# Routed expert results added into token-ordered sums by accumulating DMAs instead of being gathered back

## The edit

VectorE multiplies each slot's result by the weight of its token as it copies it from PSUM. The weights come with the gathered rows: the token rows in DRAM grow from 256 to 272 numbers, the last 16 being the token's weight for each expert, and VectorE picks the column of the slot's expert. GpSimd then adds the slot into a sum in DRAM with an accumulating indirect DMA, even slots into one sum, odd slots into another; a scatter waits for the previous one into the same sum, and is issued 8 slots behind the gathers. Empty rows go to a spare block of 128 rows. The first sum starts as the residual, the second as half the shared expert's output. At the end of the layer SyncE loads both sums in 8 chunks and VectorE adds them. `SC_LAG` is 8 and `XW` is 272. Left out of the diff below are constants, semaphore names and buffer offsets.

```diff
@@ -68,8 +71,9 @@
             return ctx.enter_context(nc.semaphore(name))
 
 
-        xn_dram = nc.dram_tensor("xn_scratch", (N, D), f32, kind="Internal").ap()
-        ys_dram = nc.dram_tensor("ys_scratch", (NS * P, D), f32, kind="Internal").ap()
+        xn_dram = nc.dram_tensor("xn_scratch", (N, XW), f32, kind="Internal").ap()
+        acc = [[nc.dram_tensor(f"sum_{f}_{b}", (N + P, D), f32, kind="Internal").ap() for b in range(2)]
+               for f in range(2)]
 
 
         w_base = -(-nc.sbuf_base // 32) * 32
...
@@ -132,6 +137,8 @@
         hii = r0(480, 544).bitcast(i32)
         lof = r0(544, 608)
         hif = r0(608, 672)
+        wsl = r0(1024, 1024 + NS)
+        scidx = r0(1024 + NS, 1024 + 2 * NS).bitcast(i32)
         rawlg = r1(0, 256)
         gsum = r1(0, 256)
         gexc = r1(256, 512)
...
@@ -300,16 +306,21 @@
 
             def xn_out(f, t):
                 sp.wait_ge(s_xn, f * NT + t + 1)
-                sp.dma_start(xn_dram[t * P:(t + 1) * P, :], xg[t % UN]).then_inc(s_xw[t % UN], 16)
-
-            def y_out(f, i, c):
-                j = i * UN + c
-                sp.wait_ge(s_yo, f * STEPS + NT + j + 1)
-                sp.dma_start(ys_dram[ds(j * P, P), :], yb[c % 2]).then_inc(s_yw[c % 2], 16)
+                sp.dma_start(xn_dram[t * P:(t + 1) * P, 0:D], xg[t % UN][:, 0:D]).then_inc(s_xw[t % UN], 16)
+
+            def shared_out(f, t):
+                sp.wait_ge(s_yo, f * STEPS + t + 1)
+                sp.dma_start(acc[f][1][t * P:(t + 1) * P, :], xres[:, t, :]).then_inc(s_ai[1], 16)
+
+            def rows(dram, t, n):
+                return dram[t * P:(t + n) * P, :].rearrange("(t p) d -> p t d", p=P)
 
             for f in range(2):
                 if f == 1:
-                    sp.wait_ge(m_s["res"], NMC)
+                    for c in range(NMC):
+                        sp.wait_ge(m_s["res"], c + 1)
+                        sp.dma_start(rows(acc[1][0], c * MT, MT), xres[:, c * MT:(c + 1) * MT, :]
+                                     ).then_inc(s_ai[0], 16)
                 for t in range(NT):
                     xn_out(f, t)
                     if f == 0 and t in LOADS_AFTER:
@@ -318,24 +329,30 @@
                     load_experts(len(LOADS_AFTER))
                 for e in range(MAMBA_E, NE - 1):
                     load_late(e)
+                sp.wait_ge(s_wd, f + 1)
+                sp.dma_start(xn_dram.rearrange("(t p) d -> p t d", p=P)[:, :, D:XW], lg[:, :, :]).then_inc(s_ww, 16)
+                if f == 0:
+                    sp.dma_start(acc[0][0][0:N, :], x_d).then_inc(s_ai[0], 16)
+                for t in range(4):
+                    shared_out(f, t)
                 sp.wait_ge(s_ht, f * STEPS + 8)
                 load_late(NE - 1)
+                for t in range(4, NT):
+                    shared_out(f, t)
                 if f == 0:
                     sp.wait_ge(s_rt, 1)
                     sp.wait_ge(s_yo, NT)
                     sp.dma_start(stage[0][:, 0:1024], wm_d[:, 0:1024]).then_inc(s_wm, 16)
                     sp.dma_start(stage[1][:, 0:512], wm_d[:, 1024:MW]).then_inc(s_wm, 16)
-                with sp.Fori(0, NS // UN) as i:
-                    for k in range(UN):
-                        y_out(f, i, k)
-            o_v = out_d.rearrange("(t p) d -> p t d", p=P)
-            with sp.Fori(0, NT // 2) as i:
                 for b in range(2):
-                    t = i * 2 + b
-
-                    sp.wait_ge(s_cd, NT * TOPK + i * 2 * TOPK + 2 * (TOPK - 1) + b + 1)
-                    sp.dma_start(o_v[:, ds(t, 1), :], xres[:, ds(t, 1), :]).then_inc(s_out, 16)
-            sp.wait_ge(s_out, 16 * NT)
+                    sp.wait_ge(s_sc[b], 16 * (NS // 2) * (f + 1))
+                for c in range(NMC):
+                    sp.dma_start(xres[:, c * MT:(c + 1) * MT, :], rows(acc[f][0], c * MT, MT)).then_inc(s_cg[c], 16)
+                    sp.dma_start(cg[c], rows(acc[f][1], c * MT, MT)).then_inc(s_cg[c], 16)
+            for c in range(NMC):
+                sp.wait_ge(s_cd, NMC + c + 1)
+                sp.dma_start(rows(out_d, c * MT, MT), xres[:, c * MT:(c + 1) * MT, :]).then_inc(s_out, 16)
+            sp.wait_ge(s_out, 16 * NMC)
 
 
         @block.gpsimd
...
@@ -373,20 +390,22 @@
             def gather(f, j):
 
                 if j >= UN:
-                    pool.wait_ge(s_xt, f * STEPS + NT + j - UN + 1)
+                    pool.wait_ge(s_xlo, f * STEPS + NT + j - UN + 1)
                 pool.indirect_dma_start(xg[j % UN], None, xn_dram,
                                         bass.IndirectOffsetOnAxis(ap=tokidx[:, j:j + 1], axis=0)
                                         ).then_inc(s_g[j % UN], 16)
 
-            def combine(f, t):
-
-                if t >= 4:
-                    pool.wait_ge(s_cd, term(f, t - 4, TOPK - 1))
-                for q in range(TOPK):
-                    n = t * TOPK + q
-                    pool.indirect_dma_start(cg[t % 4][:, q, :], None, ys_dram,
-                                            bass.IndirectOffsetOnAxis(ap=si[:, n:n + 1], axis=0)
-                                            ).then_inc(s_cg[t % 4], 16)
+            def scatter(f, j):
+
+                pool.wait_ge(s_yo, f * STEPS + NT + j + 1)
+                if j >= 2:
+                    pool.wait_ge(s_sc[j % 2], 16 * (f * (NS // 2) + j // 2))
+                elif j == 0:
+                    pool.wait_ge(s_ai[0], 16 * (1 + f * NMC))
+                else:
+                    pool.wait_ge(s_ai[1], 16 * NT * (f + 1))
+                pool.indirect_dma_start(acc[f][j % 2], bass.IndirectOffsetOnAxis(ap=scidx[:, j:j + 1], axis=0),
+                                        yb[j % 4], None, compute_op=ALU.add).then_inc(s_sc[j % 2], 16)
 
             for f in range(2):
                 for t in range(NT):
@@ -405,15 +424,15 @@
                 pool.wait_ge(s_rt, f + 1)
                 for k in range(UN):
                     pool.wait_ge(s_xw[k], 16 * (NT // UN) * (f + 1))
-                for j in range(NS):
-                    gather(f, j)
-                for b in range(2):
-                    pool.wait_ge(s_yw[b], 16 * (NS // 2) * (f + 1))
-                for t in range(NT):
-                    combine(f, t)
-                    if f == 0 and t == 0:
-                        for n in range(len(M_PARTS)):
-                            mamba_low(n)
+                pool.wait_ge(s_ww, 16 * (f + 1))
+                for j in range(NS + SC_LAG):
+                    if j < NS:
+                        gather(f, j)
+                    if j >= SC_LAG:
+                        scatter(f, j - SC_LAG)
+                if f == 0:
+                    for n in range(len(M_PARTS)):
+                        mamba_low(n)
 
 
         @block.scalar
...
@@ -665,10 +684,19 @@
                 dve.scalar_tensor_tensor(nmr[:, tt], mv[:, tt, 0], -1.0, rstd[:, tt], ALU.mult, ALU.mult
                                          ).then_inc(s_nm, 1)
 
+            d_reg = [dve.alloc_register(f"slot_expert{k}") for k in range(UN)]
+
+            def dve_experts(i, c):
+
+                if c % UN == 0:
+                    dve.reg_load(d_reg, te[0:1, ds(i * UN + c, UN)])
+
             def dve_x(base):
                 def stage(i, c):
                     b = c % 2
+                    e = dve.snap(d_reg[c % UN], min_val=0, max_val=NE - 1)
                     dve.wait_ge(s_xhi, base + i * UN + c + 1)
+                    dve.tensor_copy(wsl[:, ds(i * UN + c, 1)], xg[c % UN][:, ds(e + D, 1)])
                     dve.tensor_tensor(xT[b][1], p_xT[b][:, 0:DC * P], xT[b][0].bitcast(f32),
                                       ALU.subtract).then_inc(s_xlo, 1)
                 return stage
@@ -690,12 +718,12 @@
 
             def dve_slot_out(f, base):
                 def stage(i, c):
-                    b = c % 2
                     dve.wait_ge(s_y, base + i * UN + c + 1)
-                    if not (isinstance(i, int) and i * UN + c < 2):
-
-                        dve.wait_ge(s_yw[b], 16 * (f * (NS // 2) + i * (UN // 2) + c // 2))
-                    dve.tensor_copy(yb[b], p_y[b][:, 0:D]).then_inc(s_yo, 1)
+                    if not (isinstance(i, int) and i * UN + c < 4):
+
+                        dve.wait_ge(s_sc[c % 2], 16 * (f * (NS // 2) + i * (UN // 2) + c // 2 - 1))
+                    dve.tensor_scalar(yb[c % 4], p_y[c % 2][:, 0:D], wsl[:, ds(i * UN + c, 1)], None, ALU.mult
+                                      ).then_inc(s_yo, 1)
                 return stage
 
             def xs_low(f, t):
...
@@ -725,8 +753,9 @@
                 t = n - 4
                 if 0 <= t < NT:
                     dve.wait_ge(s_y, base + t + 1)
-                    dve.scalar_tensor_tensor(xres[:, t, :], p_yS[t % 2][:, 0:D], 0.5, xres[:, t, :], ALU.mult, ALU.add
-                                             ).then_inc(s_yo, 1)
+                    if f == 1 and t == 0:
+                        dve.wait_ge(s_ai[0], 16 * (1 + NMC))
```

(86 more changed lines are left out.)

## What the kernel has to compute

```python
x = x + 0.5 * ffn(layernorm(x))
x = x + attn(layernorm(x))        # 4 sequences of 512 tokens
x = x + 0.5 * ffn(layernorm(x))

def ffn(x):                        # 16 experts, 4 per token, H = 176
    scores = sigmoid(x @ gate_w.T) + gate_b
    weights, indices = top_k(scores, 4)
    weights = weights / weights.sum(-1, keepdims=True)
    shared_out = silu(x @ w1_shared) * (x @ w3_shared) @ w2_shared
    routed_out = sum(weights[k] * expert_out(indices[k]) for k in range(4))
    # expert_out(e) = silu((x @ w1[e]) * (x @ w3[e])) @ w2[e]
    return shared_out + routed_out

def attn(x):                       # elementwise scan over time
    xp = x @ W_in.T
    a = exp(-softplus(xp @ W_dt.T + b_dt) * exp(log_A))
    y[t] = a[t] * y[t-1] + xp[t]
    return y @ W_out.T
```

## Where the time went without the edit

| | us |
|---|---|
| median of 3 runs | 768.63 (767.54 to 769.99) |
| the profiled execution: its time | 769.58 |
| its span in the trace | 767.7 |
| TensorE busy (matmul) | 516.6 |
| VectorE busy | 500.6 |
| GpSimd busy | 349.3 |

### Profiler output for the unedited kernel

One profiled execution on the slowest core, in us unless ns is written; L12 is line 12 of the kernel. 1 busy time (PEld: TensorE's weight loads), 2 busy tenths in 40 slices (PEclk: granted clock), 3 DMA queues, 4 the chain that ended last, 5 costly groups with the idle time before them and its releaser, 6 DMA issues.

```text
span 767.7 us, 14476 instructions
## 1 busy us (share of the span) xinstructions
PE 516.6 (67%) x3538; PEld 494.3 (64%) x3539; DVE 500.6 (65%) x1345; ACT 343.5 (45%) x985; POOL 349.3 (46%) x359
## 2 busy tenths in 40 slices
PE   2923669999999990356663936699999999910000
PEld 1913659999999980355562925699999999900000
DVE  4589966777777762578866479757777777713333
ACT  2863425555555551256554525345555555500000
POOL 3494434444444407777400402254444444147774
PEclk9965569999999995677776867789999999965555
DMA  8940023444444432333200410034434434324443
GB/s 244 318 122 0 29 75 104 123 125 123 124 123 123 121 91 75 99 101 104 69 1 0 146 50 29 8 104 125 123 123 124 123 123 121 94 85 128 132 132 98
DMA packets 51435, 79.88 MB, mean 104 GB/s; under 512 B 8469, under 2 KB 37397, under 8 KB 51405
## 3 DMA queue, kind: packets, MB, share of 16 engines
q0 software_dynamic: 13824, 37.77, 17.9%
q1 hardware_dynamic: 37581, 41.75, 16.5%
HBM read 52.22 MB, written 27.26 MB: 104 GB/s over the span
## 4 chain that ended last, share of the span: by engine, by line
PE 50%; issue 18%; POOL 17%; DVE 9%; DMA 3%; ACT 2%; POOLq 0%; DVEq 0%; SPq 0%; ACTq 0%
PE bank L984 40%; POOL w_routed L387 14%; PE bank L1006 5%; PE bank L1040 4%; DMA ys_scratch<-ring_f 1%; PE bank L1049 1%; DVE xres L828 1%; POOL w_routed L344 1%; DMA ring_f<-xn_scratch,tokidx 1%; DVE ring_f L807 1%; DVE stage L752 1%; DMA w_routed<-ys_scratch,si 1%; DVE ring_f L809 1%; DVE stage L749 1%; DVE ring_f L754 1%
## 5 line engine op out<-in xcount | busy, mean ns | idle before, releaser
L984 PE MATMUL bank<-w_routed,ring_r 88*128 (+2 forms) x2016 | 336.0, 317 | 19.9 <-DVE ring_r L954 19.3
L984 PEld LDWEIGHTS bank<-w_routed,ring_r 88*128 88x128 f32 (+1 forms) x2016 | 301.7, 196 | 23.9 <-DVE ring_r L954 21.4
L377 POOL DMA_INDIRECT ring_f<-xn_scratch,tokidx x160 | 152.0, 950 | 177.9 <-PE bank L1006 172.7
L387 POOL DMA_INDIRECT w_routed<-ys_scratch,si x128 | 125.5, 980 | 74.7 <-issue 37.6
L828 DVE SCALAR_TENSOR_TENSOR xres<-w_routed,wk,xres 128x256 f32<-128x256 f32 (+1 forms) x128 | 54.7, 492 | 78.1 <-DMA w_routed<-ys_scratch,si 78.1
L688 DVE TENSOR_TENSOR ring_f<-bank,ring_f 128x176 f32<-128x176 f32 x160 | 54.6, 341 | 55.2 <-ACT ring_f L461 55.1
L984 PE MATMUL bank<-w_shared,ring_r 128*128 128x368 f32 (+1 forms) x384 | 83.5, 368 | 9.1 <-POOL w_shared L397 7.3
L680 DVE TENSOR_TENSOR ring_r<-bank,ring_r 88x256 fp32r<-88x256 f32 x160 | 67.3, 421 | 33.3 <-ACT ring_r L453 28.4
L461 ACT ACTIVATE ring_f<-bank 128x176 f32<-128x176 f32 x160 | 50.8, 317 | 79.5 <-PE bank L984 79.1
L344 POOL TENSOR_TENSOR w_routed<-raw_routed,w_routed 88x512 fp32r<-88x512 f32 (+1 forms) x31 | 48.4, 1587 | 82.4 <-ACT w_routed L434 82.4
L467 ACT ACTIVATE ring_f<-ring_f 128x176 f32<-128x176 f32 x160 | 56.1, 351 | 65.1 <-DVE ring_f L688 65.1
(11 more groups left out here) (119 smaller groups left out, 531.4 us busy)
## 6 DMA issues: line engine op xcount, KB each, us to landing
ys_scratch<-ring_f SPq DMA_DIRECT2D x160, 128.0 KB, 1.7
raw_routed<-in_w13r SPq DMA_DIRECT2D x6, 704.0 KB
xn_scratch<-ring_f SPq DMA_DIRECT2D x32, 128.0 KB, 2.6
raw_routed<-in_w13r SPq DMA_DIRECT2D x8, 352.0 KB
ring_f<-xn_scratch,tokidx POOLq DMA_INDIRECT x160
raw_routed<-in_w2r SPq DMA_DIRECT2D x6, 352.0 KB
xres<-in_x_in SPq DMA_DIRECT2D x4, 512.0 KB, 5.8
w_routed<-ys_scratch,si POOLq DMA_INDIRECT x128, 2.7
```

The source lines that it names most:

```text
L377: pool.indirect_dma_start(xg[j % UN], None, xn_dram, bass.IndirectOffsetOnAxis(ap=tokidx[:, j:j + 1], axis=0)).then_inc(s_g[j % UN], 16)
L387: pool.indirect_dma_start(cg[t % 4][:, q, :], None, ys_dram, bass.IndirectOffsetOnAxis(ap=si[:, n:n + 1], axis=0)).then_inc(s_cg[t % 4], 16)
L984: last = pe.matmul(out, a, b, start=(q == 0), stop=(q == len(terms) - 1))
```

## Timing with the edit

Slower: a run takes 10.2% more time than it did.

The kernel with the change takes 847.28 us in the median, the kernel before 769.13 us beside it; the ratio is 1.1016 (95% interval 1.0999 to 1.1034), so the change makes it slower by a tenth. One execution took 1736.42 us and is left out of the ratio; nothing on record explains it. The profiled execution of the changed kernel took 850.31 us, with a span of 848.5 us.

The account below looks back on a forecast made before the run. TensorE paced the routed pipelines and combine gathers the path behind them; GpSimd would now exceed TensorE's step. Terms 62 + 43 - 90 - 6 gave 9 us gained; the forecast was 757 us, 706 to 838 us.

Parts of the forecast that it names:

- GpSimd would become the limit: In the routed pipelines, GpSimd issues a gather and a scatter in each of 160 steps, exceeding TensorE's 2.14 us.
- The step of 2.7 us: Routed pipelines: gather plus accumulating scatter take about 2.7 us on GpSimd against 2.14 us, costing about 90 us over 160 steps.
- The gain of 43 us around the recurrence: Layer 0: sums loaded earlier and recurrence at 6.5 us per chunk instead of ten, about 43 us saved in all.
- sums loaded 19 us before the first combine of 315.55 us: Layer 0, before the recurrence: sums can be loaded some 19 us before the first combine, part of the 43 us.
- The tail: From the last matmuls to the end: about 98 us becomes about 36 us, 62 us saved.
- the 9 us for the last scatter: In the tail: the last scatter takes about 9 us, part of the predicted 36 us.
- the loads and stores, estimated at 25 us: In the tail: 4 MB in with 2 MB out, estimated at 25 us from 318 GB/s.
- The added routing arithmetic: Routing arithmetic added by the change: costs some 6 us.
- The strongest way to the other side: Pipelines: scatters wait for the one two steps before; 6 us from issue to landing gives 3 us steps, about 808 us.
- the sign: Whole kernel: faster 0.54, within 0.3% 0.04, slower 0.42.

## Looking back

### Why the prediction was wrong

The forecast was 757 us, with a range of 706 to 838 us, some 12 us below the 768.63 us of the kernel before; the measured time is 847.28 us. The forecast was summed from 62 us saved in the tail, 43 us saved around the recurrence, 90 us lost in the two routed pipelines and 6 us of added routing arithmetic. That makes 9 us gained; for the other 3 us no term is given. In the traces the four terms are 61.4, 12.2, 151 and 3.3 us, a loss of 81 us: the cost of the pipelines, 61 us too small, and the saving around the recurrence, 31 us too large, make up the miss.

The main cause is GpSimd's time for issuing accumulating scatters. GpSimd issues them in turn with the gathers that feed TensorE, and a step of the pipeline became 0.99 us of gather, 1.59 us of scatter and 0.60 us of issue, 3.18 us of GpSimd, where TensorE needs 2.14 us. The two routed pipelines grew by 151 us. With SyncE writing the slots in order instead, without GpSimd's scatters and without the routed results in the sums, and the rest of the change kept, the kernel took 688.85 us and the pipelines ran at TensorE's pace again, 7.6 us longer in all than before the change; with GpSimd's scatters writing instead of accumulating it took 748.2 us.

Point by point:

- **That GpSimd would become the limit** was foreseen, and right. In 170 us of the second pipeline TensorE was busy 169.54 us before and 132.21 us after.
- **The step of 2.7 us** is the term that failed first. With a gather's 1.24 us it leaves 1.46 us for a scatter with its issue, a little over a gather, for the reason that the destination must be read too. No scatter had been timed. It measured 1.89 us (1.59 + 0.30), the gather 1.29 us: a loss of 151 us in place of 90 us. If the reason meant bytes, the runs speak against it: with half the bytes in each row the scatter stayed at 1.59 us, and with half the rows it still took 1.44 us. The accumulating form alone costs GpSimd 0.60 us more than a plain scatter, and without it the kernel took 99 us less.
- **The gain of 43 us around the recurrence** is the other failed term; it was 12.2 us: from the last matmul of the first pipeline to the second layer's first normalisation there were 135.4 us before and 123.2 us after. The forecast let the recurrence run at 6.5 us a chunk, once eight gathers a chunk (ten us) no longer paced it. But 6.5 us was read where the last chunks drain, and the gathers did not set the pace: before the drain the chunks' results come 11.4 to 12.3 us apart before, after, and with no indirect DMA behind the pipeline at all. What sets that pace is not shown. The other part, sums loaded 19 us before the first combine of 315.55 us, took the second chunk's combine for the first: that of the first chunk had started at 296.40 us and went on from 305.00 us.
- **The tail** was right: a saving of 62 us was forecast and 61.4 us measured, from 93.5 to 32.1 us, counted from the end of the last matmul. Of its parts, the 9 us for the last scatter had no row behind them, and it landed 11 us after the last matmul; the loads and stores, estimated at 25 us, took 21.2 us.
- **The added routing arithmetic**, 6 us forecast without a row, measured 3.3 us: the first pipeline starts 2.0 us later, and from the second layer's first normalisation to its first slot gather 1.3 us were added (75.1 against 73.8 us).
- **The strongest way to the other side** was a chain of scatters: each waits for the one two steps before, and if one lands 6 us after its issue, a step takes 3 us and the kernel 808 us. That is not what happened, though the sign came out so, and its 3 us lie near the measured 3.18 us by coincidence. In 170 us of the pipeline GpSimd waited for no earlier scatter, so each landed within the two steps of 6.4 us; as the pipeline ran dry, two of the last three took 3.7 and 3.8 us from their start. What filled the steps was GpSimd's own time.

The Trainium skill says in "Perfetto Trace Analysis", section "DMA Instruction — SWDGE (GPSIMD)", that the end shown for such a DMA is when the descriptors have been written, not when the data has moved. The trace agrees that the time shown ends before the landing: a gather shows 0.99 us and lands 2.8 us after its issue in the median. In "DMA: Bandwidth & Descriptors", section "Anatomy of one DMA — SWDGE (gpsimd) path", the Trainium skill calls descriptor generation "small, variable" among the fixed costs of one DMA. For the latency of a single DMA that may do; here two of them per step, 0.99 and 1.59 us, set the time of the pipeline, and the measurement decides. The same line of the Trainium skill says that many descriptors can be emitted before the incremental cost shows; here 64 rows more cost 0.15 us, a tenth of the scatter.

What stays open is why the accumulating form costs GpSimd 0.60 us more, and whether that is the same for any number of rows: a plain scatter of fewer rows was not run. One lead is in the traces: GpSimd's queue moved the same 43.27 MB in 30720 packets with accumulating scatters and in 15360 with plain ones. By the 0.15 us that 64 rows, and 64 packets, made, the difference is an estimated 0.23 us of the 0.60 us.

### What to carry to other kernels

Before work moves onto an engine that feeds a pipeline, add up that engine's whole time per step, issue included, and compare it with the step of the engine that sets the pace: here even a plain scatter (0.99 + 0.97 + 0.60 us) did not fit into 2.14 us, and the accumulating one cost 151 us in the pipelines to save 61 us of tail and 12 us around the recurrence. An indirect form that the trace has not shown yet should be priced by running it once, not by likeness to another. And the pace of a staged recurrence is read from the spacing of its results in the middle (here some 12 us), not from its last chunks (6.5 us).

### What the runs showed of the hardware

An accumulating indirect scatter of 128 rows of 1 KB occupies GpSimd for 1.59 us, a plain one for 0.99 us, and a gather of 1088-byte rows for 0.95 to 0.99 us; between two such instructions back to back lie 0.30 us. Rows of 512 bytes leave the accumulating one at 1.59 us; 64 rows instead of 128 bring it to 1.44 us. With plain scatters GpSimd's queue moved the same bytes in half the packets. In the emptied pipeline two of the last three accumulating scatters landed 3.7 and 3.8 us after they started, an earlier one 4.6 us.
